# An attention iteration's first turn of probabilities is placed between the last two token tiles' turns

### Which function is being tuned?

```python
# attention: x is (4, 1024, 512), 4 groups of 4 heads, head size 128
q = jnp.einsum('bim,ghmd->bghid', x, w_aq)
k = jnp.einsum('bim,gmd->bgid', x, w_ak)
v = jnp.einsum('bim,gmd->bgid', x, w_av)
q = _rope(q)
k = _rope(k)
s = jnp.einsum('bghid,bgjd->bghij', q * qk_mult, k * qk_mult)
s = s - INF_APPROX * (i < j)
p = jax.nn.softmax(s, axis=-1)
o = jnp.einsum('bghij,bgjd->bghid', p, v)
r = jnp.einsum('bghid,ghdm->bim', o, w_ao)
...
x = x + _layernorm(_L0_attn_ref(_layernorm(x)))
x = x + _layernorm(_L0_ffn_ref(_layernorm(x)))   # 32 experts, 4 per token, and a shared one
```

### Which lines change?

The order of turns has the probabilities' turn 0 ahead of the last tile's query and key turns, on all three engines. As that shifts the last tile by one place, queries and keys take their bank from their place in the order, and the last tile's query turn uses bank 1 and its key turn bank 0. On ScalarE the cast of turn 0 stands before the normalization `x_norm`; on VectorE its remainder stands after `row_max(2)`.

```diff
-TURNS = [(kind, t) for t in range(NT) for kind in "qk"] + [("s", 0)]
+TURNS = [(kind, t) for t in range(NT - 1) for kind in "qk"] + [("s", 0), ("q", NT - 1), ("k", NT - 1)]
...
# lo_tile (VectorE), hi_tile (ScalarE), turn_tile (TensorE), each for q and k alike
-                    nc.scalar.copy(qTh[:, :, t * P:(t + 1) * P], TP[:, 0].rearrange("p (h n) -> p h n", h=H)).then_inc(tp_hi, 1)
+                    nc.scalar.copy(qTh[:, :, t * P:(t + 1) * P], TP[:, TURN_OF[("q", t)] % 2].rearrange("p (h n) -> p h n", h=H)).then_inc(tp_hi, 1)
...
# VectorE
                 lo_tile(NT - 2)
                 row_max(2)
+                lo_step(it, 0)
                 lo_tile(NT - 1)
                 row_max(3)
                 recip(2)
-                lo_step(it, 0)
...
# ScalarE
                 hi_tile(NT - 2)
+                hi_step(it, 0)
                 x_norm(it, 0)
                 hi_tile(NT - 1)
                 exp(2)
-                hi_step(it, 0)
...
# TensorE
                 scores(3)
+                turn_step(it, 0)
                 turn_tile(NT - 1)
-                turn_step(it, 0)
```

More of the change, by code:

```diff
@@ L679, in lo_tile @@
                     v.wait_ge(tp_hi, it * TG + (NT + TURN_OF[("q", t)] + 1))
-                    nc.vector.tensor_tensor(qTl[:, :, t * P:(t + 1) * P], TP[:, 0].rearrange("p (h n) -> p h n", h=H),
+                    nc.vector.tensor_tensor(qTl[:, :, t * P:(t + 1) * P], TP[:, TURN_OF[("q", t)] % 2].rearrange("p (h n) -> p h n", h=H),
                                             qTh[:, :, t * P:(t + 1) * P].bitcast(F32), ALU.subtract).then_inc(tp_lo, 1)
                     v.wait_ge(tp_hi, it * TG + (NT + TURN_OF[("k", t)] + 1))
-                    nc.vector.tensor_tensor(kTl[:, t * P:(t + 1) * P], TP[:, 1, 0:P],
+                    nc.vector.tensor_tensor(kTl[:, t * P:(t + 1) * P], TP[:, TURN_OF[("k", t)] % 2, 0:P],
                                             kTh[:, t * P:(t + 1) * P].bitcast(F32), ALU.subtract).then_inc(tp_lo, 1)
@@ L910, in hi_tile @@
                     act.wait_ge(tp_done, it * TG + (NT + TURN_OF[("q", t)] + 1))
-                    nc.scalar.copy(qTh[:, :, t * P:(t + 1) * P], TP[:, 0].rearrange("p (h n) -> p h n", h=H)).then_inc(tp_hi, 1)
+                    nc.scalar.copy(qTh[:, :, t * P:(t + 1) * P], TP[:, TURN_OF[("q", t)] % 2].rearrange("p (h n) -> p h n", h=H)).then_inc(tp_hi, 1)
                     act.wait_ge(tp_done, it * TG + (NT + TURN_OF[("k", t)] + 1))
-                    nc.scalar.copy(kTh[:, t * P:(t + 1) * P], TP[:, 1, 0:P]).then_inc(tp_hi, 1)
+                    nc.scalar.copy(kTh[:, t * P:(t + 1) * P], TP[:, TURN_OF[("k", t)] % 2, 0:P]).then_inc(tp_hi, 1)
                 def copy_out(t):
@@ L1128, in turn_tile @@
                     for h in range(H):
-                        ins = nc.tensor.transpose(TP[:, 0, h * P:(h + 1) * P], t1[t % 2][:, h * D:(h + 1) * D], ident)
+                        ins = nc.tensor.transpose(TP[:, TURN_OF[("q", t)] % 2, h * P:(h + 1) * P], t1[t % 2][:, h * D:(h + 1) * D], ident)
                     ins.then_inc(tp_done, 1)
                     bank_free(it, ("k", t))
-                    nc.tensor.transpose(TP[:, 1, 0:P], t1[t % 2][:, H * D:RW], ident).then_inc(tp_done, 1)
+                    nc.tensor.transpose(TP[:, TURN_OF[("k", t)] % 2, 0:P], t1[t % 2][:, H * D:RW], ident).then_inc(tp_done, 1)
                 def scores(k):
```

### What does the profiler show before the change?

The page is one execution under the profiler, slowest core; times in us unless marked ns, Lnnn a source line. Parts: engine busy times, 40 slices in busy tenths (PEclk is TensorE's granted clock), DMA queues, the critical chain, the costliest instruction groups (busy, mean ns, idle before and its releaser), DMA issues. The chain is left out here.

```text
span 3444.1 us, 65601 instructions
## 1 busy us (share of the span) xinstructions
PE 3242.5 (94%) x17685; PEld 2696.3 (78%) x17703; DVE 2088.4 (61%) x4115; ACT 1606.2 (47%) x3560; POOL 1815.7 (53%) x2228
## 2 busy tenths in 40 slices
PE   6999999999999999999999999957998999999978
PEld 5888788887888788878888888846786888788866
DVE  5665656656657566566566665757663454445548
ACT  2544545545445454464454544541223555555544
POOL 4554655646446455464464554655124555555548
PEclk9999999999999999999999999968999999999999
DMA  2211103212113121111320211136315888888877
GB/s 97 68 32 46 53 29 114 74 31 62 31 50 104 50 68 42 39 56 35 102 77 29 68 32 46 53 117 236 116 65 143 186 203 173 199 190 181 188 185 259
DMA packets 232167, 338.21 MB, mean 98 GB/s; under 512 B 20848, under 2 KB 106096, under 8 KB 231184
## 3 DMA queue, kind: packets, MB, share of 16 engines
q1 hardware_dynamic: 198672, 244.43, 22.4%
q0 software_dynamic: 33280, 91.02, 13.5%
HBM read 225.00 MB, written 110.38 MB: 97 GB/s over the span
## 5 line engine op out<-in xcount | busy, mean ns | idle before, releaser
L631 DVE TENSOR_TENSOR ptl<-TP,pth 128x512 fp32r<-128x512 f32 x576 | 396.5, 688 | 313.8 <-ACT pth L862 311.9
L862 ACT CAST pth<-TP 128x512 fp32r<-128x512 f32 x576 | 339.4, 589 | 439.2 <-PE TP L1071 439.1
L437 POOL TENSOR_TENSOR work<-work,cst 128x320 f32<-128x320 f32 x128 | 112.3, 878 | 574.4 <-ACT work L921 574.4
L1035 PE MATMUL S<-wph,shared 128*128 128x512 f32 (+1 forms) x1024 | 365.4, 357 | 1.4 <-DVE shared L625 1.4
L1037 PE MATMUL S<-wph,shared 128*128 128x512 f32 (+1 forms) x1024 | 346.3, 338 | 0.0
L1036 PE MATMUL S<-wpl,shared 128*128 128x512 f32 (+1 forms) x1024 | 345.7, 338 | 0.0
L1869 POOL DMA_INDIRECT acc_d<-yb,idy x144 | 229.3, 1592 | 200.9 <-ACT yb L1920 182.5
L456 POOL TENSOR_SCALAR prob<-prob,rinv 128x128 f32<-128x128 f32 (+5 forms) x336 | 249.4, 751 | 157.7 <-DVE rinv L721 157.6
L709 DVE TENSOR_REDUCE negmax<-S 128x1 f32<-128x640 f32 (+5 forms) x320 | 330.2, 1032 | 3.1 <-PE S L1155 1.0
L1035 PE MATMUL S<-kTh,shared 128*128 128x512 f32 (+3 forms) x640 | 258.5, 404 | 5.9 <-DVE work L690 5.9
L1035 PE MATMUL O<-pth,vh 128*128 128x512 f32 x576 | 250.3, 434 | 4.5 <-DVE ptl L631 1.6
(11 more groups left out here) (329 smaller groups left out, 9121.6 us busy)
## 6 DMA issues: line engine op xcount, KB each, us to landing
raww<-in_L_ffn_w_dram SPq DMA_DIRECT2D x95, 512.0 KB, 5.3
stage<-in_L_attn_w_aq_dram SPq DMA_DIRECT2D x68, 256.0 KB, 3.5
stage<-in_L_attn_w_ao_dram SPq DMA_DIRECT2D x64, 256.0 KB, 2.6
slots<-in_L_attn_x_dram SPq DMA_DIRECT2D x64, 256.0 KB, 2.6
xt_d<-slots SPq DMA_DIRECT2D x64, 256.0 KB, 2.8
a<-acc_d SPq DMA_DIRECT2D x64, 256.0 KB, 4.0
shared<-xt_d POOLq DMA_DIRECT2D x6, 2048.0 KB, 11.5
acc_d<-x SPq DMA_DIRECT2D x1, 8448.0 KB, 28.1
```

The source lines that it names most:

```text
L631: nc.vector.tensor_tensor(ptl[:, n % 2], TP[:, TURN_OF[("s", n)] % 2], pth[:, n % 2].bitcast(F32), ALU.subtract).then_inc(tp_lo, 1)
L862: nc.scalar.copy(pth[:, n % 2], TP[:, TURN_OF[("s", n)] % 2]).then_inc(tp_hi, 1)
L1035: mm(out, ah, bh, start=first, stop=False)
```

### How long did it take before?

| what | value |
|---|---|
| profiled execution | 3445.87 us, span 3444.1 us |
| TensorE matmul busy | 3242.5 us, 94% of the span |
| VectorE, ScalarE, GpSimd busy | 61%, 47%, 53% |
| turns of probabilities (L1071), idle time before them | 26.1 us, of it 21.1 us until the query remainder (L680) |
| granted TensorE clock, 359.0 to 364.6 us | 1.00 |
| granted TensorE clock, 364.6 to 368.3 us | 0.55 |
| granted TensorE clock, 1196.5 to 1202.0 us | 1.00 |

### What was predicted before the run?

TensorE was taken to bound the kernel (94% busy) where the change acts. Scores 1.4 us later in 16 iterations gave 22 us, less a little absorbed by later gaps: 3480 us, 8 times in 10 between 3462 and 3498.

### Faster or slower?

New time over old: 1.0085, so slower.

| | median | runs | ratio to before |
|---|---|---|---|
| before | 3457.65 us | 4, from 3452.84 to 3461.81 us | |
| changed | 3485.94 us | 4, from 3480.08 to 3494.59 us | 1.0085, 95% interval 1.0069 to 1.0102 |

The change makes the kernel 0.85%, some 28 us, slower. The profiled execution of before (3445.87 us) was one of its faster ones and that of the changed kernel (3494.59 us, span 3492.8 us) its slowest, at mean granted clocks of 0.978 and 0.968; the difference of the two spans, 48.7 us, overstates the cost, so the tables of waits are compared here and the medians give the size.

What follows compares the result with a forecast made beforehand.

Steps and rivals of the forecast that it cites:

- The delay: Scores of set 4, around the last token tile: start at about 1202.45 instead of 1201.08, 1.4 us later in each of 16 iterations.
- The displaced query cast: On ScalarE, the 0.83 us activation of the slots runs first, so the query's cast starts at 1200.3 instead of 1198.87.
- both casts: ScalarE's casts of probabilities and query; set 2's exponentials (1.25 us) follow them, at about 1201.2 instead of 1199.51.
- could add some: A stretch at granted clock 0.55 behind TensorE's gaps might add time; no size given.
- The strongest other way: Activation and exponentials find slack, TensorE's 1.29 us gap closes with nothing in its place: 3441 us; faster by over 0.3%: 0.08.

### Why was the prediction right, and where it leaned on the wrong step?

**The outcome and its main cause.** The change makes the kernel 28 us slower (3485.94 us against 3457.65 us, ratio 1.0085). The main cause is that the exponentials of score set 2 come later around the last token tile, and with them the scores of set 4, which overwrite what the exponentials read. Counted from the first of the turns behind score set 3, set 4's scores start 3.96 us after it instead of 2.91, in the means of 16 iterations at the full clock, which both kernels keep there when their idle gaps are filled: 16 x 1.05 = 17 us. Two chains bring the delay and end together. On ScalarE the cast of the probabilities and the normalization now run ahead of the query's cast; and the last key turn reuses the bank of the probabilities' first turn and waits 1.04 us for its remainder, with the key's cast and the exponentials behind it. With the exponentials placed ahead of the key's cast and the normalization put back, both chains were cut and the kernel took 3460.15 us (1.0015). The other 11 us or so are clock: the new gaps make it fall more often. With TensorE's idle gaps filled by useless matmuls, so that the clock stays up, the changed kernel took 3456.86 us (1.0010 of before) and the kernel before 3441.37 us (0.9952): between these two the change costs some 20 us (12 to 28), the waits alone.

**The direction and the time held, the time in part by luck.** Forecast were 3480 us, between 3462 and 3498, and scores of set 4 that start 1.4 us later in each iteration, 22 us in all, with nothing for the clock. Measured were 1.05 us at the full clock, 17 us in all, and some 11 us of clock. The delay was put a third too high and the clock left out, and the two errors partly cancel.

**The displaced query cast came as forecast, and was not needed for the loss.** The prediction put the loss down to the 0.83 us normalization that came between the casts on ScalarE. It did come there: in one iteration of the changed kernel's trace, whose first turn of probabilities starts at 368.20 us, the normalization starts at 369.42 us and the query's cast only at 370.14, and the second turn of probabilities did wait for the query's remainder. But with the normalization put back ahead of the casts the kernel took 3484.64 us (1.0090), no less than the changed one: TensorE's waits for the query's remainder fell from 23.5 to 14.2 us in all, and 7.0 us came up as a new wait for the exponentials.

**The wait of the key turn was missed.** This is the step that failed. The prediction let set 2's exponentials follow "both casts" and dated them by the query's delay. It did not see that the key turn takes the bank two places after the first turn of probabilities and so waits for its remainder: 16.6 us over the 16 iterations, none before. In the same iteration of the changed kernel the key turn ended at 370.63 us and the query's cast at 370.71 us, and the key's cast starts at 370.67 us without idle time ahead of it: either chain alone puts it there. That the key turn's suffices is shown, as nothing was gained with the normalization put back. That the normalization's would suffice as well is read from these times; no run has the key turn free and the normalization displaced. With the exponentials moved ahead of the key's cast as well, the scores started 3.14 us after the first turn at the full clock instead of 3.95, although the key turn waited 1.04 us as before: its wait costs little by itself, and much through what stands behind it in ScalarE's list.

**The delay was oversized.** The sum of the durations on ScalarE put the exponentials 3.0 us after the first turn; in the changed kernel they start 370.83 - 368.20 = 2.63 us after it. Each instruction there starts about 0.1 us before the one ahead of it is recorded as ended: the normalization at 369.42 us behind a cast recorded from 368.94 us for 0.58 us. TensorE's idle time grew by less than the scores' delay, from 34.7 to 44.8 us, 10 us in all. The rest is recorded as busy: the turns run in three separate bursts where there were two, and the last turn of a burst has no other beside it.

**The clock was named but left out of the sum.** The prediction had that a fall "could add some" and put nothing of it into the sum. In the changed kernel's four runs the granted clock was 0.968 to 0.972, in 19 runs of the kernel before 0.973 to 0.978. The Trainium skill, "TensorE: Matmul & The Clock Gate", section "Terms", puts the cost of a throttled stretch at about its length times the share of the clock that is missing. The runs agree within the rounding of the clock, which is 1.7 us for each execution: between the changed kernel's executions of 3478.3 and 3492.8 us of span the clock went from 0.972 to 0.968, and (0.032 x 3492.8) - (0.028 x 3478.3) = 14.4 us stands against 14.5 us. By the same account (1 - clock) x span is 87 us in the mean of those 19 runs of before and about 103 us in the changed kernel's four, 16 us more, with some 12 us left for the waits. The filled kernels give 9 us of clock and 20 of waits, the distances in the traces 11 and 17. All agree that both parts are there; how the 28 us divide is known only within those bounds, as a wait that falls into a slow stretch is counted with either.

**The strongest other way did not come.** It had the old gap of 1.29 us close with nothing in its place, for 3441 us. The wait for the query's remainder ahead of the second turn of probabilities did shrink, from 1.29 to about 0.9 us, but the key turn's 1.04 us stood beside it.

### What carries over to other kernels?

With two alternating buffers, moving one use ahead moves every later use by one place: write down for each of them what it now waits for, and follow each engine's list up to the next instruction that frees a shared buffer, as that one sets the end. A move of one suspected instruction tests little where two chains end together: here it showed only that the other chain was as long, and the time came back once both were cut. Compare distances at the same granted clock: one and the same kernel showed 3.53 us where the clock had fallen and 3.14 us where it had not. And where idle gaps lie close together, read the granted clock behind them, and compare variants with the gaps filled as well as without.

### What did the runs show of the hardware?

Useless matmuls made the kernel faster. Five of 512 bf16 columns in each of 16 iterations, in a gap that had been 1.29 us, took the kernel before from 3460.34 to 3441.37 us; seven took the changed kernel to 1.0010 of before. Single idle times of 0.82, 1.04 and 0.95 us, with TensorE busy for 1.39 of 4.18 us, were followed by a stretch at 1.2 GHz, and so it was in all 16 iterations of the changed kernel's profile. With 2.97 of 4.26 us busy, and the same chain around it, none followed in any of the 16. The Trainium skill, "TensorE: Matmul & The Clock Gate", section "HAM oscillation — how this bites in real kernels", describes a kernel that starts each of its stages cold after a wait; here it is the same in kind, after gaps of about 1 us each that came close together. Nor is a fall certain: the kernel before, with idle times of about 0.8 and 1.3 us at the same place, had one there in 3 of 16 iterations of its profile. Its runs spread from 3441.98 us at a granted clock of 0.978 to 3463.40 us at 0.973.
